# Products of zeros behind the maximum's units, the last deviations behind the last scatter, and the sums' loads four loops ahead

### What does this kernel compute?

```python
# x: 2048 x 256 tokens, ctx: 1601 x 256, float32 throughout
x = layernorm(x + self_attention(x))            # 8 heads of 64: softmax(q) @ (softmax(k)^T @ v) @ Wo + bo
Q, K, V = x @ Wq + bq, ctx @ Wk + bk, ctx @ Wv + bv   # 16 heads of 16
attn = softmax(Q @ K^T / 4)                     # per head, 2048 x 1601
x = layernorm(x + (attn @ V) @ Wo + bo)
probs = softmax(x @ gate_w.T)
top_w, top_idx = top_k(probs, 4)                # weights scaled to a sum of 1
moe = sum of top_w * (silu(x @ w1[e].T) * (x @ w3[e].T)) @ w2[e].T over the 4 experts e
shared = (silu(x @ sw1.T) * (x @ sw3.T)) @ sw2.T
x = layernorm(x + moe + shared)
```

### What does the change do?

There are three parts. (1) `fill` multiplies zeros by zeros, 256 columns, into a PSUM bank whose content nobody reads at that time: after the first unit of loops 19 to 23, after the second where the loop has no queries' product, behind each of the units between the front and attention, and twice each in attention's steps 0 and 1. These are 8, 8 and 4 products. (2) The powers and normalisations of token tiles 12 and 13 leave the loop; on GpSimd they follow the last scatter, 12 and 13 as one instruction, and VectorE normalises 12, 13 and 14 behind the sums of tile 14. Their stores move to the end too. (3) The load of each token tile's expert rows is issued four loops ahead of the sum instead of three.

```diff
--- before.py
+++ after.py
@@ -53,6 +53,8 @@
 FIRST_UNIT_AT = 13
 STACKED_AT = (3, 16)
 UNITS_IN_LOOP = 2 * (FRONT - FIRST_UNIT_AT)
+FILLED_FROM = TILES + 3
+FILLED_STEPS = 2
 ONE_PAIR = 6
 STACK_MAX_AT = 11
 MOVE_NUM_AT = 3
@@ -107,6 +109,7 @@
 AHEAD, BEHIND = 3, 3
 WHOLE_SILU = 10
 X_AHEAD = 8
+GIVEN_AHEAD = 4
 EXPERT_LOAD = 4
 IDLE_PRODUCTS = 3
 EK_RING = 4
@@ -451,9 +454,6 @@
                 if t % PAIR == 0:
                     INVERT_VARIANCE_AT[i + 4] = t
                 NORMED_AT.setdefault(i + 5, []).append(t)
-            elif t < TILES - PAIR:
-                INVERT_VARIANCE_AT[i + 2] = t
-                NORMED_AT.setdefault(i + 3, []).append(t)
         SCATTER_AT = {14 + (3 * k) // 2: divmod(k, TPC) for k in range(TOPK * TPC)}
         SORT_AT = {}
         for stage, first, pace in ((0, 166, 0.8), (1, 196, 0.75)):
@@ -731,17 +731,18 @@
             for i in range(-X_AHEAD, len(WORK) + BEHIND):
                 if LOADED_EARLY <= i + X_AHEAD < len(WORK):
                     load_tile(i + X_AHEAD)
-                if i + 3 in COMBINE_AT:
-                    if COMBINE_AT[i + 3] in DONE_BEFORE:
-                        all_given(DONE_BEFORE[COMBINE_AT[i + 3]])
-                    load_given(COMBINE_AT[i + 3])
+                if i + GIVEN_AHEAD in COMBINE_AT:
+                    t = COMBINE_AT[i + GIVEN_AHEAD]
+                    if t in DONE_BEFORE:
+                        all_given(DONE_BEFORE[t])
+                    load_given(t)
                 for t in NORMED_AT.get(i - 1, ()):
                     store_row(t)
                 if i == 52:
                     load_order(1)
             all_given(SLOT_TILES)
             load_given(TILES - 1)
-            for t in range(TILES - 3, TILES):
+            for t in range(GATE_FIRST, TILES):
                 store_row(t)
             sp.wait_ge(out_written, 16 * TILES)
 
@@ -846,7 +847,7 @@
                         in_=y_out[:, v % Y_SLOTS, :], in_offset=None).then_inc(y_stored[v % Y_SLOTS], 16)
 
             def inverse_variance(t):
-                k, w = t % TPC, PAIR if t < GATE_FIRST else 1
+                k, w = t % TPC, PAIR if t < TILES - PAIR else 1
                 pool.wait_ge(d_var, t + w)
                 pool.tensor_tensor(rstd[:, k:k + w], var_eps[:, k:k + w], half_neg[:, 0:w], ALU.pow).then_inc(d_rstd, 1)
 
@@ -947,7 +948,7 @@
                     give(i - 3)
                 if i in INVERT_VARIANCE_AT:
                     inverse_variance(INVERT_VARIANCE_AT[i])
-            for t in range(TILES - PAIR, TILES):
+            for t in (GATE_FIRST, TILES - PAIR, TILES - 1):
                 inverse_variance(t)
 
 
@@ -1317,12 +1318,19 @@
                                        kstack[rows_of, g * PAIRS + p, keys], start=True, stop=True)
                 mm.then_inc(max_scores, 1)
 
+            def fill(to):
+
+
+                pe.matmul(to[:, 0:DIM], attnT[:, 0, 0:P], attnT[:, 0, 0:DIM], start=True, stop=True)
+
             for i in range(FRONT):
                 first, second = units_at(i)
                 if 0 < i < TILES:
                     query(i)
                 if first is not None:
                     max_unit(first)
+                if i >= FILLED_FROM:
+                    fill(bank(2))
                 t = i - ATTEND
                 if 0 <= t < TILES:
                     pe.wait_ge(qT_copied, t + 1)
@@ -1359,6 +1367,8 @@
                     mm.then_inc(qT_ready, 1)
                 if second is not None:
                     max_unit(second)
+                if i >= FILLED_FROM and not queries_at(i):
+                    fill(bank(2))
                 for c, f in queries_at(i):
                     pe.wait_ge(x1T_copied, TPC * (c + 1))
                     if c + f >= 1:
@@ -1640,6 +1651,8 @@
                     max_unit(u)
                 scores(s, 2)
                 scores(s, 3)
+                for n in range(2 if s < FILLED_STEPS else 0):
+                    fill(bank(NUM_BANK))
                 behind_scores(s)
             for s in range(LAST_GROUP, STEPS):
                 for j in range(GROUP):
@@ -2155,7 +2168,7 @@
 
             def give_out(t):
                 k = t % TPC
-                dve.wait_ge(d_rstd, t // PAIR + 1 if t < GATE_FIRST else t - GATE_FIRST + GATE_FIRST // PAIR + 1)
+                dve.wait_ge(d_rstd, t // PAIR + (2 if t == TILES - 1 else 1))
                 dve.tensor_scalar(sums[:, t, :], sums[:, t, :], meanvar[:, k, 0:1], rstd[:, k:k + 1],
                                   ALU.subtract, ALU.mult).then_inc(out_ready, 1)
 
@@ -2275,7 +2288,8 @@
                     sum_stats(COMBINE_AT[i - 1])
                 if i in COMBINE_AT:
                     add_given(COMBINE_AT[i])
-            give_out(TILES - 2)
+            for t in range(GATE_FIRST, TILES - 1):
+                give_out(t)
             add_given(TILES - 1)
             sum_stats(TILES - 1)
             give_out(TILES - 1)
```

### What does the profiler show before the change?

One profiled execution on the slowest core, in us unless ns is written; L12 is line 12 of the kernel. 1 busy time (PEld: TensorE's weight loads), 2 busy tenths in 40 slices (PEclk: granted clock), 3 DMA queues, 4 the chain that ended last, 5 costly groups with the idle time before them and its releaser, 6 DMA issues.

```text
span 947.8 us, 19121 instructions
## 1 busy us (share of the span) xinstructions
PE 894.3 (94%) x6843; PEld 513.0 (54%) x6843; DVE 712.4 (75%) x1142; ACT 665.9 (70%) x1487; POOL 301.8 (32%) x363
## 2 busy tenths in 40 slices
PE   9998999889999999999999999999989999999993
PEld 5776876444444444444444444444444377778772
DVE  5324779799999998888998888998898164311676
ACT  4433675248888888888888788887778945666662
POOL 2608796510000000030000020004443616775664
PEclk9998999879999999999999999999999999999997
DMA  9206946611435221001000000002244424455895
GB/s 328 77 1 131 131 118 126 126 54 41 142 93 164 78 66 25 17 22 25 23 15 25 25 13 25 26 12 84 83 129 135 142 79 125 140 161 168 271 305 177
DMA packets 69840, 93.07 MB, mean 98 GB/s; under 512 B 15254, under 2 KB 52632, under 8 KB 69686
## 3 DMA queue, kind: packets, MB, share of 16 engines
q1 hardware_dynamic: 62068, 70.06, 27.3%
q0 software_dynamic: 6928, 18.82, 5.4%
q10 hardware_dynamic: 752, 2.98, 1.9%
HBM read 50.34 MB, written 39.40 MB: 95 GB/s over the span
## 4 chain that ended last, share of the span: by engine, by line
PE 67%; DVE 13%; POOL 6%; DMA 5%; issue 5%; ACT 4%; SPq 0%; POOLq 0%; DVEq 0%; ACTq 0%
PE psum L1407 20%; PE psum L1315 16%; PE psum L1393 9%; DVE mpart L1764 8%; PE psum L1590 3%; PE psum L1239 2%; PE psum L1334 2%; PE psum L1204 2%; DMA given_d<-y_out,x_in 2%; POOL given_d L842 2%; PE psum L1367 2%; ACT region L1145 2%; DMA given<-given_d 2%; PE psum L1265 2%; POOL sorted_d L818 2%
## 5 line engine op out<-in xcount | busy, mean ns | idle before, releaser
L1145 ACT ACTIVATE region<-psum 128x512 f32<-128x512 f32 (+1 forms) x832 | 448.4, 609 | 96.8 <-PE psum L1393 82.5
L1764 DVE TENSOR_REDUCE mpart<-psum 128x2 f32<-128x1024 f32 x384 | 462.0, 1222 | 32.8 <-PE psum L1315 28.6
L1407 PE MATMUL psum<-region 128*32 128x256 f32 (+1 forms) x3120 | 248.8, 391 | 1.9
L1315 PE MATMUL psum<-kstack,qstack 63*128 63x512 f32 (+1 forms) x1024 | 215.2, 448 | 14.1 <-DVE mpart L1764 12.9
L1315 PEld LDWEIGHTS psum<-kstack,qstack 63*128 63x128 f32 x1024 | 89.5, 187 | 183.9 <-issue 130.5
L1393 PE MATMUL psum<-qstack,kstack 64*128 64x512 f32 (+1 forms) x832 | 175.0, 409 | 0.3 <-DMA qstack<-max_d 0.3
L1407 PEld LDWEIGHTS psum<-region 128*32 128x32 f32 (+1 forms) x3120 | 61.9, 108 | 110.4 <-issue 80.6
L1393 PEld LDWEIGHTS psum<-qstack,kstack 64*128 64x128 f32 (+1 forms) x832 | 111.5, 182 | 15.8 <-ACT region L1145 13.0
L900 POOL TENSOR_TENSOR attnT<-num_c,den_c 128x512 f32<-128x512 f32 x7 | 9.1, 1306 | 325.4 <-DMA den_c<-den_d 325.4
L842 POOL DMA_INDIRECT given_d<-y_out,x_in x79 | 79.6, 1008 | 54.9 <-ACT y_out L1125 44.2
L1590 PE MATMUL psum<-w_all,xT_in 128*128 x316 | 83.2, 386 | 6.1 <-DVE act_h L2130 2.5
(11 more groups left out here) (281 smaller groups left out, 985.9 us busy)
## 6 DMA issues: line engine op xcount, KB each, us to landing
x_in<-sorted_d SPq DMA_DIRECT2D x79, 129.0 KB, 2.4
sorted_d<-x_in SPq DMA_DIRECT2D x6, 1548.0 KB, 7.9
given<-given_d SPq DMA_DIRECT2D x16, 512.0 KB, 4.8
qstack<-qparts_d SPq DMA_DIRECT2D x96, 64.0 KB, 2.3
qparts_d<-region SPq DMA_DIRECT2D x8, 512.0 KB, 3.0
kparts_d<-region SPq DMA_DIRECT2D x4, 800.5 KB, 12.0
kstack<-kparts_d SPq DMA_DIRECT2D x6, 400.2 KB, 10.0
kstack<-kparts_d ACTq DMA_DIRECT2D x6, 400.2 KB, 14.1
```

The costliest lines, as they stand in the source:

```text
L1145: act.activation(prob[0:rows_of, s % 3, j, :], ring(n)[0:rows_of], ACT.Exp).then_inc(ring_read, 1)
L1315: mm = pe.matmul(bank(unit_bank(u) + side)[:, at * w:(at + 1) * w], qstack[rows_of, buffer(G), p, t * P:(t + 1) * P], kstack[rows_of, g * ...
L1407: mm = pe.matmul(bank(NUM_BANK)[VW * j:VW * (j + 1), q], vals[0:r, g, kt, j, :], prob[0:r, s % 3, j, q], start=(kt == 0 and half == 0), st ...
L1764: dve.tensor_reduce(mpart[:, G % 2, qt, :, p, n], both, X, ALU.max).then_inc(max_read, 1)
```

### How long did it take before?

| what | value |
|---|---|
| median of 3 runs | 951.26 us (946.14 to 954.43) |
| the profiled execution's time | 949.6 us |
| its span | 947.8 us |
| TensorE (PE) busy | 894.3 us, 94% |
| VectorE (DVE) busy | 712.4 us, 75% |
| ScalarE (ACT) busy | 665.9 us, 70% |
| GpSimd (POOL) busy | 301.8 us, 32% |
| chain of waits, by engine | PE 67%, DVE 13%, POOL 6%, DMA 5%, issue 5%, ACT 4% |

### What did the forecast say?

In the front's last loops VectorE was taken to wait for TensorE at half clock, at the end the last load for the last scatter. Terms: 2.2 + 0.5 + 0.3 = 3.0 us off 951.26, so 948.2 us, range 944.5 to 952.5.

### Faster or slower?

Run time stayed within half a per cent, up by 0.3%.

The kernel after took 952.45 us (median of 42 runs, 949.37 to 957.43), the kernel before 949.78 us beside it (42 runs). The ratio is 1.003, with a 95% interval of 1.002 to 1.0041: slower by 0.3% (0.2 to 0.41%), some 2.8 us, where faster was forecast. The profiled execution's span is 951.6 us.

What follows compares the result with a forecast made beforehand.

Steps and rivals of the forecast that it cites:

- The forecast within 1%: Whole kernel: time within 1% of before, chance 0.88; faster by over 1% had 0.07, slower by over 1% 0.05.
- one fits behind each unit of scores: Front's last loops: a product of zeros takes 0.49 us at full clock, VectorE's read of a unit 1.18 us.
- The 16 products in the front: Front's last loops: if the clock stays up, queries' product gives back 1.8 us, slow units some 0.4 us: 2.2 us.
- the low clock at 192 to 204 us: Later low stretch, 196 to 200 us: lifting the clock gives next to nothing, as VectorE was busy throughout.
- The loads four ahead: Loads of sums one loop earlier: no help for the worst stall, 2.96 us; 0.3 us gained on the others.
- The powers behind the last scatter: Kernel's end: two powers of about 0.6 us leave GpSimd's queue ahead of the last scatter; 0.5 us gained, part hidden.
- The way to the other side: Zeros don't hold the clock up: sixteen products at 0.98 us, VectorE waits about 0.4 us behind each of ten; 954 us.

### Why was the prediction wrong?

The prediction was 948.2 us, 3.0 us faster; measured were 952.45 us against 949.78 us, 0.3% slower (interval 0.2 to 0.41%). The forecast within 1% was right, but the direction was not. That the range, up to 952.5 us, just held the time was luck: it was counted from a median of three runs of before, 951.26 us, and from the 949.78 us of 42 runs it would have ended at 951.0 us.

**The main cause.** The four products of zeros in attention's steps 0 and 1. Taken out of the kernel after, they alone brought it from a ratio of 1.003 to 0.999 of before (0.9973 to 1.0007); added to the 16 in the front, they brought the kernel with products alone from 950.43 to 954.06 us. The traces show 1.9 us of it in place: from the first queries' product to the first weighing of values it takes 74.08 us without them and 75.98 to 76.09 us with them. In the trace of after TensorE works in the order written: the second pair starts at 201.69 us, behind the step's last scores (201.27 us, which had waited 0.28 us for ScalarE), and the first weighing at 202.76 us, behind the pair. So each pair's 1.13 us is added and doesn't fill a wait. VectorE, which had read units without a pause, then waits 0.42 and 1.17 us. They buy nothing: without them the clock was 1.00 in both steps. The medians differ by 3.6 and 3.5 us, nearly twice what the traces show in place; intervals of some 0.15% around each ratio allow for part of that, and the rest is open.

**The step of the prediction that failed here.** It priced a product of zeros at 0.49 us and said that one fits behind each unit of scores, in the time VectorE takes to read one. It had no such test for the four in attention and no term for them: its sum took them as free, and its account of the way to a slower kernel counts sixteen products. In the steps they don't stand behind a unit but behind the scores, two at a time. With the four the two steps took 5.63 us (197.13 to 202.76 us), without them 3.66 us, and VectorE reads their four units in 4.7 us (2.36 us for two). The term that was left at nothing measured 1.9 us in the trace and some 3.5 us in the time.

**The 16 products in the front: right in place, not seen in the time.** Forecast was 2.2 us back, if the clock stays up. It stayed at 1.00 from 180 to 204 us, the queries' product fell from 3.78 to 1.98 us, and the way from the first queries' product to the first weighing shrank from 76.34 to 74.08 us, 2.26 us. That the low clock at 192 to 204 us costs next to nothing was right too: in one execution without any product of zeros, of the kernel with only the powers moved, the clock fell only after the queries' products, between 188 and 192 us, and the way was 74.14 us. In the time, however, the 16 alone are a ratio of 0.9991 (0.9974 to 1.0008), 0.9 us and not told from none.

**The loads four ahead: no gain, and a loss when alone.** Forecast was 0.3 us gained. Alone they cost 0.24% (0.1 to 0.38%). The prediction had seen the mechanism, that such a load waits for scattered rows and holds back two loads of tiles, and left it unpriced, as if that wait ended in TensorE's slack. In these traces it doesn't: SyncE's wait for scattered rows from 870 us on rose from 10.3 to 17.7 us in the kernel after, and TensorE's wait for a tile near 918 us from 0.76 to 1.65 us, to 2.85 us with the loads alone. With only the loads moved that wait for no scatter, the ratio was 0.9997 (0.9979 to 1.0015). That points to the waits in the queue and not to the transfers, though the last token tiles' transfers then stayed where they were too. In the kernel after this loss is not shown. With the loads put back to three ahead it had a ratio of 1.0009 (0.9989 to 1.0029), whose interval meets that of after. With the loads four ahead and only the four products taken out it had 0.999, although SyncE waited 18.5 us and TensorE 0.9 us for the late tile. Nor do the parts add: measured alone, the 20 products and the loads come to 0.53%, together with the powers to 0.3%. Why is open.

**The powers behind the last scatter: mis-sized.** Forecast was 0.5 us, from a shorter queue on GpSimd; alone they measured 1.0001 (0.9985 to 1.0016). GpSimd did gain: in the trace of after the last scatter started 7.04 us after the last tile's inner product began instead of 8.50 us. But the last load was issued 10.71 us after it instead of 10.99 us: from the scatter's start to that load it took 3.67 us instead of 2.50 us. And the rows were added 4.06 us after the load was issued instead of 3.72 us. In the trace of after the scatters run beside the load before the last (issued at 935.51 us, its rows added at 939.81 us). That this load slows them is an inference.

**The way to the other side.** The strongest way to a slower kernel that the prediction named was that the zeros don't hold the clock up, with 954 us. That didn't happen. The mean granted clock was 0.989 in the runs of after and 0.980 in the runs of before (medians), so a low clock lasted about 21 us instead of 38 us ((1 - clock) x 2 x span), and the kernel was slower all the same. The Trainium skill, "TensorE: Matmul & The Clock Gate", section "HAM oscillation — how this bites in real kernels", prices time at the low clock at half its length. By that page of the Trainium skill an estimate for the 17 us is 8.5 us. The measurement decides: the front gave back 2.26 us, since TensorE was the last to be waited for in only part of it.

**What stays open.** Of the 2.26 us the ratio of the 16 products alone shows 0.9 us, and the four products cost more in the time than in place. One stretch could hold both differences. From the first expert tile's transpose to the second-to-last shared tile, which no part of the change touches, it took 119.3 to 120.3 us in the four kernels without products of zeros and 120.2 to 126.1 us in the five with them. In it TensorE waited for late tiles between 828 and 862 us, 0.3 to 1.0 us in the four and 2.0 to 4.8 us in the five; in three of the five the clock also fell at 836 to 844 us. The two groups of waits don't overlap, but there is one profile of each kernel (with only the products the profiled executions were the slowest of their twelve, with only the powers moved the fastest), nothing in the traces read here shows why the tiles are late, and no experiment was made of it. The clock also fell within attention, at 568 to 576 us in after; it did so at 640 and 680 us in two other kernels with products of zeros, but in one without them too, at 432 us, and in two with them not at all. So it isn't the price of having held it up.

### What carries over to other kernels?

Work that only keeps TensorE's clock up is free only where TensorE waits behind it for another engine. Look for that wait at the very place in the instruction order, and stop the products where the real work has become dense enough: here the 16 in the front held the clock, and four more in attention's first two steps cost 0.4% for nothing. Give every place where they stand its own test and its own term. Before a load is moved forward in a queue of loads, look at what its issue waits for; if that isn't ready earlier, the loads behind it can become late instead, as they did here with only the loads moved, at a cost of 0.24%.

### What did the runs show of the hardware?

Products whose operands are all zeros, between real ones, held the granted clock up. At 196 to 200 us it was 1.00 in all five kernels with them and 0.50 in all four without; in the kernel after it was 1.00 from 96 us to 568 us. The 1.2 GHz level came at different places in kernels with the same work in the front: just before 180 us to 188 us and again from 192 us in the kernel before, and only after 188 us in the kernel with the powers moved. The same page of the Trainium skill says, in its section "What's actually happening", that the clock has two levels, and this case's traces agree, 0.50 and 1.00 being the levels of whole stretches. The Trainium skill also says there that the same kernel warms up differently from run to run; no kernel was traced twice here, so the case shows it only between kernels that are alike up to that place. Where a stretch shows a value between, as 0.67 at 572 to 576 us, the step is taken to lie within it.

From the start of the last indirect store by GpSimd to SyncE's load that waits for it took 2.50 to 3.59 us in the five kernels with the powers in the loop, and 3.26 to 4.58 us in the four with them behind that store.
